# Graph layers: the prologue's loads, clearing and one copy rearranged

**Profiler page.** The page is one execution under the profiler, slowest core; times in us unless marked ns, Lnnn a source line. Parts: engine busy times, 40 slices in busy tenths (PEclk is TensorE's granted clock), DMA queues, the critical chain, the costliest instruction groups (busy, mean ns, idle before and its releaser), DMA issues.

```text
span 6406.2 us, 178157 instructions
## 1 busy us (share of the span) xinstructions
PE 4555.6 (71%) x37698; PEld 3653.1 (57%) x37699; DVE 4161.8 (65%) x17872; ACT 3937.8 (61%) x9817; POOL 4565.3 (71%) x4793
## 2 busy tenths in 40 slices
PE   2555566666656665665566567779999999999997
PEld 1444455455444544554455456667777777777777
DVE  4755555555545555555555556678787888888787
ACT  0555566566655665665566568457777777777772
POOL 6577777777777777777777777167777777777772
PEclk9977778778777787777778778679999999999996
DMA  2222222222212222222222222211111111111111
GB/s 69 45 40 41 41 42 42 42 41 42 41 40 41 42 42 40 42 42 40 41 42 42 41 41 47 40 32 30 30 30 30 29 28 29 29 29 29 28 28 28
DMA packets 664710, 243.22 MB, mean 38 GB/s; under 512 B 572106, under 2 KB 587764, under 8 KB 664002
## 3 DMA queue, kind: packets, MB, share of 16 engines
q0 software_dynamic: 152112, 158.10, 11.0%
q1 hardware_dynamic: 511989, 78.71, 7.0%
HBM read 221.91 MB, written 14.53 MB: 37 GB/s over the span
## 4 chain that ended last, share of the span: by engine, by line
PE 35%; issue 27%; DVE 12%; ACT 12%; ACTq 8%; DVEq 4%; another core or an unknown queue 1%; SPq 0%; DMA 0%; POOL 0%; POOLq 0%
PE MP L1579 7%; PE MP L1388 7%; ACT rank_rows_t L1682 5%; PE MP L1590 5%; ACT L L1693 3%; PE EDP L1573 3%; PE HB L1573 3%; ACTq L1693 3%; PE EDP L1467 3%; DVEq L1189 2%; PE MP L1386 2%; DVE acc L1201 2%; ACTq L1663 2%; DVE rank_rows_t L1227 2%; ACT acc L1674 2%
## 5 line engine op out<-in xcount | busy, mean ns | idle before, releaser
L631 POOL DMA_INDIRECT arena<-in_x_dram,idxg x3125 | 2962.3, 948 | 1020.9 <-issue 966.0
L683 POOL DMA_INDIRECT arena<-x_by_node,L x1589 | 1524.7, 960 | 542.6 <-issue 461.8
L946 DVE SCALAR_TENSOR_TENSOR L<-iota,loT,EDP 128x128 f32<-128x128 f32 x3136 | 958.5, 342 | 718.8 <-PE EDP L1467 714.1
L1579 PE MATMUL MP<-arena 128*128 128x192 bf16 x9457 | 1189.2, 246 | 0.3 <-ACT arena L1785 0.3
L1386 PE MATMUL MP<-zrow 1*99 1x512 bf16 x782 | 350.3, 448 | 1176.1 <-DVE U L972 720.3
L1673 ACT ACTIVATE acc<-MP 99x511 f32 x782 | 466.4, 596 | 1096.2 <-PE MP L1388 959.2
L1388 PE MATMUL MP<-U,L 128*99 128x128 f32 x6256 | 1042.9, 319 | 0.0
L1785 ACT ACTIVATE arena<-EDP 128x392 bf16<-128x392 f32 x1536 | 764.4, 499 | 417.0 <-PE EDP L1573 416.9
L1388 PEld LDWEIGHTS MP<-U,L 128*99 128x99 f32 x6256 | 852.7, 193 | 207.1 <-issue 207.1
L1579 PEld LDWEIGHTS MP<-arena 128*128 128x128 bf16 x9457 | 858.8, 98 | 164.5 <-issue 0.7
L1785 ACT ACTIVATE arena<-HB 128x392 bf16<-128x392 f32 x1536 | 741.5, 497 | 142.1 <-PE HB L1573 140.7
(11 more groups left out here) (288 smaller groups left out, 5877.6 us busy)
## 6 DMA issues: line engine op xcount, KB each, us to landing
arena<-in_x_dram,idxg POOLq DMA_INDIRECT x3125, 2.4
L<-in_edge_attr_dram SPq DMA_DIRECT2D x781, 64.0 KB
arena<-x_by_node,L POOLq DMA_INDIRECT x1589, 2.4
tile_lists<-lsb SPq DMA_DIRECT2D x25, 128.0 KB
acc<-in_x_dram SPq DMA_DIRECT2D x1, 3104.0 KB
L<-tile_lists SPq DMA_DIRECT2D x96, 32.0 KB
arena<-in_x_dram SPq DMA_DIRECT2D x13, 224.0 KB
x_by_node<-arena SPq DMA_DIRECT2D x13, 224.0 KB
```

The source lines that it names most:

```text
L631: g.indirect_dma_start(Gt[:, half * BT + k * GT + j, :], None, x[:, :], bass.IndirectOffsetOnAxis(ap=idxg[:, half, k * GT + j:k * GT + j + ...
L683: g.indirect_dma_start(ring[:, s % 2 * GT + j, :], None, x1_dram[:, :], bass.IndirectOffsetOnAxis(ap=lst_idx[:, s, 2 * GT + j:2 * GT + j + ...
L946: return v.scalar_tensor_tensor(out=selj[:, j, :], in0=iota[:, :], scalar=loT[:, bass.ds(q0 + j, 1)], in1=EDb[sl][:, j, :], op0=ALU.is_equ ...
L1579: mm = t.matmul(SB, A[half][:, h, :], X[:, half * HH + h, :], start=(half == 0 and h == 0), stop=(half == 1 and h == HH - 1), skip_group_c ...
```

**Timings so far.**

| what | value |
|---|---|
| median of the runs | 6412.99 us |
| profiled execution: its own time / span of its trace | 6407.96 / 6406.2 us |
| granted TensorE clock, mean | 0.846 |
| PE / DVE / ACT / POOL busy | 71% / 65% / 61% / 71% |
| L631 gathers | 3125, 948 ns each, 1020.9 us of idle before them |
| L683 gathers (layer 1) | 1589, 960 ns each |
| DMA, mean over the span | 38 GB/s |

**Task.**

```python
# layer 0: attention over the incoming edges of each node
z = h @ fc_w.T
es, ed = z @ attn_w[0, :64], z @ attn_w[0, 64:]
e = leaky_relu(es[src] + ed[dst], 0.01)
w = exp(e - emax[dst])                      # emax: segment maximum
alpha = w / segment_sum(w)[dst]
h_out = zeros.at[dst].add(alpha[:, None] * z[src])
x = layernorm(x + h_out)
# layer 1: mean of messages
messages = concat([x[src], edge_attr], 1) @ msg_w + msg_b
agg = segment_sum(messages, dst) / max(deg, 1)
x = layernorm(x + (x @ self_w + self_b + agg))
```

**Modification.** The node table's 97 full rows are loaded as 96 and 1; the loads of `src` are issued from ScalarE's queue; `acc` is cleared by ScalarE (copies with scale 0, at most 1792 columns each) and no longer by VectorE's memset; the target's score vector is an operand read straight from PSUM and `vdb` goes.

```diff
             with nc.allow_non_contiguous_dma(...):
                 sp.wait_ge(pads, 2)
-                for t, e, ld in ((dst_i[:, :, :], dst, ld_dst), (src_i, src, ld_src)):
-                    full, rest = by_tile(e)
-                    sp.dma_start(t[:, 0:NB - 1, :], full).then_inc(ld, 16)
-                    sp.dma_start(t[0:LASTQ, NB - 1, :], rest).then_inc(ld, 16)
-
                 full, rest = by_tile(dst)
+                sp.dma_start(dst_i[:, 0:NB - 1, :], full).then_inc(ld_dst, 16)
+                sp.dma_start(dst_i[0:LASTQ, NB - 1, :], rest).then_inc(ld_dst, 16)
                 sp.wait_ge(prev_set, 1)
...
             sp.wait_ge(xhi_set, 1)
-            sp.dma_start(xhi[0:NHI - 1, :], x[0:(NHI - 1) * P, :].rearrange("(h l) d -> h (l d)", l=P)).then_inc(ld_xhi, 16)
+            for h0, h1 in ((0, NHI // 16 * 16), (NHI // 16 * 16, NHI - 1)):
+                sp.dma_start(xhi[h0:h1, :], x[h0 * P:h1 * P, :].rearrange("(h l) d -> h (l d)", l=P)).then_inc(ld_xhi, 16)
...
-            v.tensor_copy(R1[:, D:D + 1], ident[0:CS, CS - 1:CS])
-            d.did(v.tensor_copy(vdb[:, :], B[2][:, 128:128 + D]))
+            d.did(v.tensor_copy(R1[:, D:D + 1], ident[0:CS, CS - 1:CS]))
             d.wait()
-            v.wait_ge(set_p, 6)
             v.tensor_copy(R0[0:D, 0:D], B[2][0:D, 256:256 + D])
-            v.wait_ge(ld_xhi, 32)
+            v.wait_ge(ld_xhi, 48)
             xh3 = xhi.rearrange("h (l d) -> h l d", d=D)
-            d.did(v.tensor_tensor(xh3, xh3, vdb[0:NHI, :].unsqueeze(1).to_broadcast([NHI, P, D]), ALU.mult))
+            d.did(v.tensor_tensor(xh3, xh3, B[2][0:NHI, 128:128 + D].unsqueeze(1).to_broadcast([NHI, P, D]), ALU.mult))
...
             v.memset(SR[:, :, :, CS - 1:CS], 1.0).then_inc(ea_ones, 1)
-            v.wait_ge(pair_st, 16)
-            v.memset(acc[:, :], 0.0).then_inc(acc_zero, 1)
...
         @block.scalar
         def _(a):
+            a.wait_ge(pads, 2)
+            full, rest = by_tile(src)
+            a.dma_start(src_i[:, 0:NB - 1, :], full).then_inc(ld_src, 16)
+            a.dma_start(src_i[0:LASTQ, NB - 1, :], rest).then_inc(ld_src, 16)
+
+            a.wait_ge(consts, NCONST)
+            a.wait_ge(pair_st, 16)
+            a.wait_ge(last_set, 1)
+            for k in range(0, ACCW, RC * P // CG):
+                n = min(RC * P // CG, ACCW - k)
+                w = a.activation(acc[:, k:k + n].rearrange("p (c r) -> p c r", r=P),
+                                 onesr[:, :].unsqueeze(1).to_broadcast([P, n // P, P]), ACT.Copy, scale=0.0)
+            w.then_inc(acc_zero, 1)
             a.wait_ge(r0_ld, 32)
             a.wait_ge(acc_zero, 1)
```

More of the change, by code:

```diff
@@ L86, in gnn_layers @@
     assert BB % 2 == 0 and NB % 2 == 0 and NHI % 2 == 0 and DI % UN == 0 and UN % SL == 0 and (NBUF + GT) * HH * W <= 2 * (NB * BB + NT + 2 * WIN) and NL == NB - 3 and RC - DI <= GI - DI
+    assert NHI // 16 * 16 < NHI - 1
     assert NCG % 2 == 0 and N - 1 + WIN < ACCW and BT - LASTQ < GT
@@ L141, in gnn_layers @@
         acol = sb("acol", [D, 2])
-        vdb = sb("vdb", [P, D])
         ED = sb("ED", [NHI, P])
```

**Predicted.** GpSimd's gather stream was taken as the bound: closing its hole gives 40 + 7 = 47 us, less some 4 for stuck gathers; from 6412.99, with a spread of 10 below it, 6368 us, range 6352 to 6386.

**After the run.** Run time went down by 0.64%.

The changed kernel takes 6366.85 us (median, 6356.4 to 6374.12), the kernel before 6408.23 us in the runs beside it. The ratio is 0.9936 with a 95% interval of 0.9922 to 0.9951: 41 us faster, 31 to 50 by the interval. The profiled execution took 6356.4 us, its span is 6354.5 us.

The account below looks back on a forecast made before the run.

Parts of the forecast that it names:

- The stream of gathers sets the end: GpSimd, layer 0: one gather about each 1.25 us bounds the layer; a microsecond counts only if it brings the stream forward.
- The table load is what delays the scores, by 45 us: Prologue: TensorE idles 45.4 us for weights queued behind the node table; without it scores release at 175 us, closing GpSimd's hole.
- The 45 us of the sum: Term in the scores' release time, 227 - 45 - 7 = 175 us, for TensorE's wait for the weights.
- Moving the source nodes brings 7 us: Prologue: source nodes on the other queue let prev loads issue at about 5 instead of 15.01 us; 7 us counted.
- Clearing on ScalarE is neutral: Prologue: clearing 13056 columns on ScalarE costs at most 18 us, taken as 12, with no effect on the time.
- The dropped copy of the score vector is nothing: Prologue: the dropped copy was sized at 0.21 us.
- The gather of 8.47 us was laid to stores at that moment: GpSimd at 172 us: one gather took 8.47 us beside the stores, used as precedent for gathers getting stuck.
- The 4 us set aside for gathers stuck behind the faster table load: GpSimd's gathers: some 4 us taken off the 47 us gain for a gather or two stuck behind the faster table load.
- 2 for the spread: Starting time: 6412.99 us for the kernel before, with a spread of 10 us below it, considered in taking 6368.

**Why the prediction was right, and where its steps were off.**

The main cause of the 41 us: in the kernel before, GpSimd's stream of gathers, which sets the length of layer 0, stood still for 40.27 us because the first scores came late, and they came late because the node table was loaded as 97 rows. Loaded as 96 and 1, the hole is gone, and the first gather behind it (the 113th, the first of block 1) starts at 183.13 instead of 227.25 us. By the traces the whole gain comes only together with two of the other parts, the clearing on ScalarE and the vector read from PSUM: they keep two long VectorE instructions from holding up single gathers.

- **The stream of gathers sets the end; only what brings it forward counts.** Right. The 44.1 us by which the 113th gather is earlier are 45.0 us at the 3125th, the last of layer 0. With the prologue left as it was and only the gathers' wait for the first scores taken away, the kernel took 6375.99 us against 6411.37, although the scores came as late as before.
- **The table load is what delays the scores, by 45 us, and without it they come before block 0's gathers end.** Right. TensorE starts on the weights 46.3 us earlier (122.81 against 169.10). The scores that release the 113th gather are there at 178.2 us, where 175 was reckoned, and block 0's gathers end at 182.8. The three other parts without the split took 6403.03 us against 6411.37 and the hole was 44.39 us. With the 97 rows in the changed kernel but from ScalarE's queue, so that no load of SyncE's stood behind them, the kernel took 6401.79 us and VectorE still waited for the table until 167.88 us, 127 us after its issue. The trace's transfer records show the load packet by packet: before, 97 packets of 32 KB of 1.24 us each run one behind another, 120 us of work in 124; after, the same 97 packets take 2.31 us each and all lie within 18 us, so on average 12.6 run at once. From the first packet's start to the last one's end it is 122 to 126 us in the four traces with one load of 97 rows and 18 in the four with 96 and 1. Why a load of 97 rows runs so, and which DMA engine carried a packet, the records do not show. The 45 us of the sum are TensorE's whole wait of 45.4; that the split would take away all of it was the author's estimate, which no row of the kernel before shows. The runs show 46.3 us in its place, and 45.5 with the split alone (123.60 against 169.10).
- **Moving the source nodes brings 7 us.** Mis-sized: 0.86 us (the first gather at 35.49 against 36.35). The loads of the preceding targets were issued 9.4 us earlier, but their issue took 6.30 and 13.09 us instead of 2.91 and 8.00, and ended at 25.02 instead of 25.96 us. Why the issue took longer is not shown. The 7 us was an estimate that no run shows. That the two streams share what moves their packets is borne out by the transfer records: from 15 to 25 us, 4556 packets of 512 bytes start before, all in SyncE's queue, and 5143 after, 2252 in SyncE's and 2891 in ScalarE's; the second queue brings 13% more and no more.
- **Clearing on ScalarE is neutral.** Right in length (11.73 us where 12 were reckoned, against 10.94 on VectorE; 0.90 ns a column in pieces of at most 1792, where the 688 ns for 512 are 1.34), wrong in effect. VectorE's clearing holds up one of GpSimd's gathers, which then takes 13.5 us. Before, that fell into the hole and cost nothing. With the clearing put back on VectorE in the changed kernel, block 1's gathers started 12.5 us later (6375.57 us in all).
- **The dropped copy of the score vector is nothing.** The copy is, at 0.21 us, but the step looked at the copy and not at the operand. With both operands in SBUF a gather beside the product takes 9.2 us, with one in PSUM 0.94. In the changed kernel with the copy in SBUF put back alone, block 1's gathers started 7.6 us later (6369.33 us in all).
- **The gather of 8.47 us was laid to stores at that moment.** Wrong. It lay beside the product over the table (171.24 to 179.91 us). With the 97-row load kept and the three other parts changed, the same stores are issued beside the product, at 169.10 us, and the gathers there take 0.94 to 0.95 us; in the changed kernel with the product's vector in SBUF the gather is long (9.22 us), though these stores were issued from 98 to 104 us and it started at 125. The 4 us set aside for gathers stuck behind the faster table load were not needed; none from 39 to 68 us is over 1.03 us.

That 6368 us met 6366.85 to 1.2 us is in part luck. The sum took 43 us of gain, and 2 for the spread, from 6412.99; measured were 41 us from 6408.23, the kernel before being 4.8 us faster in the runs beside the result. Inside the sum two errors cancel: 7 - 4 = 3 us in the sum for things that brought 0.86, and nothing for the shorter stall, 8.47 to 5.15, which brought 3.3. Written out, the hole, the shorter stall and the earlier start are 40.3 + 3.3 + 0.9 = 44.5 us, against 44.1 at the 113th gather.

The largest error does not show in the total, since the change came whole. For the split alone the same reasoning gave 40 to 45 us; its 113th gather came 23.0 us earlier, its last 16.2, and its time fell by 30 (6381.06 against 6411.37). Closing the hole uncovered stalls that had hidden in it, and two of the parts taken for neutral remove the two longest of them.

What the times alone do not show: with the vector in SBUF or the clearing on VectorE put back singly the kernel took 6369.33 and 6375.57 us, and the intervals of both ratios cover the changed kernel's. That each costs time rests on the traces, on 7.6 and 12.5 us of stream. GpSimd's longest idle stretch behind layer 0 varies from 104.9 to 120.9 us between the traces, more than either.

**What to carry to other kernels.**

Find the engine whose stream sets the stage, look for its holes, and follow each back to what opened it; here a load of 97 rows whose packets ran one behind another for 124 us, issued on another queue 150 us before the hole opened. Then ask what ran unnoticed inside the hole: once it is closed, that meets the stream, and a part that looks neutral may be what makes the gain whole. Parts of one change are not to be summed from their single effects: by the start of the 113th gather the split alone brings 23.0 us and the rest alone 4.4, both together 44.1.

**What the runs showed of the hardware.**

- Some VectorE instructions hold up an indirect DMA that GpSimd is issuing until they end, though the program has neither wait for the other. A gather of 0.94 us takes 8.5 to 9.2 us beside a product with two SBUF operands (98x8192 f32, 8.67 us), 4.5 to 5.2 beside a comparison with two (4.7 to 4.8 us), 3.7 beside another with two (3.85 us; the first gather of every trace), and 13.5 beside a clearing of 128x13056 f32, whose row is 10.94 us and which with the 2.66 us of idle ahead of it comes to 13.6. For the product and the clearing this is shown by putting each back alone; for the comparisons it is read from their place beside the gathers. The same product with its second operand in PSUM, a sum over 98x8192 (8.69 us) and 11.73 us of clearing on ScalarE leave gathers at 0.94 to 0.96. Why the second operand's place decides it for the product (9.22 us against 0.94), and why the clearing, which reads nothing from SBUF, holds a gather too, no run here shows.
- For the loads of single words (4 bytes a packet) the start of an issue row said little: issued 9.4 us earlier, the loads of the preceding targets took 6.30 and 13.09 us of issuing in place of 2.91 and 8.00, and what waits for them started 0.9 us earlier.
